# A graph network layer on one core: TensorE does layer 3 of the group behind ahead of layer 2 in every turn

**Profile.** One profiled execution on the slowest core, in us unless ns is written; L12 is line 12 of the kernel. 1 busy time (PEld: TensorE's weight loads), 2 busy tenths in 40 slices (PEclk: granted clock), 3 DMA queues, 4 the chain that ended last, 5 costly groups with the idle time before them and its releaser, 6 DMA issues.

```text
span 528.0 us, 14155 instructions
## 1 busy us (share of the span) xinstructions
PE 497.5 (94%) x3184; PEld 414.3 (78%) x3185; DVE 494.1 (94%) x2013; ACT 486.6 (92%) x1675; POOL 360.5 (68%) x408
## 2 busy tenths in 40 slices
PE   3599999999999999999999999999999999999980
PEld 2478888888888888888888877888888888888860
DVE  5899999999999999999999999999999999999951
ACT  2279999999999999999999999999999999999980
POOL 5547777777777777777777767777777777777541
PEclk9999999999999999999999999999999999999995
DMA  4456666666665665665656756666666666656211
GB/s 130 113 147 193 192 186 197 198 183 180 195 186 185 192 186 183 197 188 176 197 173 189 199 172 180 190 188 184 191 186 184 187 193 183 189 183 189 92 61 37
DMA packets 102173, 91.81 MB, mean 174 GB/s; under 512 B 13160, under 2 KB 89445, under 8 KB 102084
## 3 DMA queue, kind: packets, MB, share of 16 engines
q0 software_dynamic: 15760, 51.43, 30.1%
q1 hardware_dynamic: 86324, 39.41, 26.8%
HBM read 65.19 MB, written 25.60 MB: 172 GB/s over the span
## 4 chain that ended last, share of the span: by engine, by line
ACT 39%; PE 39%; issue 15%; DVE 3%; POOL 1%; ACTq 1%; DVEq 0%; POOLq 0%
ACT squares L575 13%; PE agg_ps L992 11%; ACT x_hat L524 8%; PE h_ps L1015 7%; PE y_ps L1025 6%; ACT x_hi L536 6%; PE h_ps L1005 4%; PE x_ps L978 4%; PE h_ps L1006 4%; ACT y_ps L567 4%; PE h_ps L1007 4%; ACT std L515 3%; ACT h L558 2%; ACT h L551 2%; ACT agg_hi L544 1%
## 5 line engine op out<-in xcount | busy, mean ns | idle before, releaser
L457 POOL TENSOR_TENSOR x_keep<-x_in,beta_all 128x512 f32<-128x512 f32 x98 | 124.9, 1275 | 102.5 <-DVE neg_mean L776 99.5
L992 PE MATMUL agg_ps<-one_hot,edges 128*128 128x88 f32 (+1 forms) x1176 | 144.8, 273 | 0.0
L1025 PEld LDWEIGHTS y_ps<-w3c,h 128*128 128x128 f32 x784 | 102.5, 191 | 48.5 <-issue 46.2
L992 PEld LDWEIGHTS agg_ps<-one_hot,edges 128*128 128x128 f32 x1176 | 140.3, 193 | 0.3 <-DVE one_hot L810 0.2
L287 POOL TENSOR_TENSOR result<-result,x_keep 128x512 f32<-128x512 f32 x97 | 123.4, 1272 | 10.4 <-DVE result L829 7.7
L829 DVE SCALAR_TENSOR_TENSOR result<-y_ps,rstd,gamma_all 128x128 f32<-128x128 f32 x392 | 110.4, 344 | 0.1
L1025 PE MATMUL y_ps<-w3c,h 128*128 128x128 f32 x784 | 103.4, 275 | 1.4 <-ACT y_ps L567 1.4
L1015 PE MATMUL h_ps<-h,w2s 128*128 128x512 f32 x196 | 104.2, 613 | 0.1
L575 ACT ACTIVATE squares<-y_ps 128x128 f32<-128x128 f32 x392 | 102.9, 290 | 0.0
L575 ACT ACTIVATION_READ_ACCUMULATOR squares<-y_ps 128x1 f32 x392 | 87.7, 224 | 0.0
L524 ACT ACTIVATE x_hat<-x_in,neg_mean,rstd 128x128 f32<-128x128 f32 x196 | 85.6, 490 | 0.0
(11 more groups left out here) (108 smaller groups left out, 732.9 us busy)
## 6 DMA issues: line engine op xcount, KB each, us to landing
edges<-in_edge_attr_dram SPq DMA_DIRECT2D x588, 64.0 KB, 2.7
x_in<-in_x_dram POOLq DMA_DIRECT2D x98, 256.0 KB, 4.1
out_dram<-result POOLq DMA_DIRECT2D x97, 256.0 KB, 2.6
dst_i<-in_dst_dram SPq DMA_DIRECT2D x1, 195.3 KB
out_dram<-result SPq DMA_DIRECT2D x1, 168.0 KB
w<-in_L_gnn_W_dram SPq DMA_DIRECT2D x2, 64.0 KB, 2.3
dst_win<-in_dst_dram,row_i POOLq DMA_INDIRECT x5, 2.6
w2s<-in_L_gnn_W_dram SPq DMA_DIRECT2D x1, 64.0 KB, 2.5
```

Of the source, the lines that this page charges most:

```text
L457: pool.tensor_tensor(kept(t), x_in[:, t.ring(X_BUFS), :].rearrange("p (r f) -> p r f", r=ROWS), beta_all[:, :].unsqueeze(1).to_broadcast([ ...
L992: last = pe.matmul(sums[:, :, q:q + n], edges[:, t.ring(EDGE_BUFS), w, :], hots[:, w, :, 0:n], start=True, stop=True)
L1025: last = pe.matmul(y[:, r * P:(r + 1) * P], h2[:, t.ring(PAIR), r * P:(r + 1) * P], w3c[:, :], start=False, stop=(r == ROWS - 1), skip_gro ...
```

**Starting point.**

| what | value |
|---|---|
| median of 3 runs | 529.97 us (529.09 to 530.06) |
| the profiled execution | 529.55 us, its span 528.0 us |
| TensorE (PE) busy | 497.5 us (94%) |
| VectorE (DVE) busy | 494.1 us (94%) |
| ScalarE (ACT) busy | 486.6 us (92%) |
| GpSimd (POOL) busy | 360.5 us (68%) |
| busy from 60 to 160 us | PE 100.00, ACT 99.35, DVE 98.25, POOL 72.97 us |
| granted TensorE clock from 60 to 160 us | 1.00 |
| chain that ended last | ACT 39%, PE 39%, issue 15% |

**Computes.**

```python
h = jnp.maximum(_layernorm(x, axis=-1), 0.0)
agg = jax.ops.segment_sum(edge_attr, edge_index[1], num_segments=N_NODES)
h = jnp.concatenate([h, agg], axis=-1)
h = jax.nn.relu(h @ W1 + b1)          # layer 1
h = jax.nn.relu(h @ W2 + b2)          # layer 2
h = h @ W3 + b3                       # layer 3
return x + _layer_norm(h, ln_gamma, ln_beta)
```

**Patch.** In every turn TensorE issues layer 3 of the group behind ahead of layer 2 of the turn's own group. Nothing else is touched.

```diff
@@ -1039,12 +1039,8 @@
                     if is_first(at(1)):
                         turn_dst(range(1, TILES), y_ps[1])
                         keep_clock_up(6)
-                    if is_last(at(0)):
-                        layer3(at(-1))
-                        layer2(at(0))
-                    else:
-                        layer2(at(0))
-                        layer3(at(-1))
+                    layer3(at(-1))
+                    layer2(at(0))
                     if is_first(at(0)):
                         pe.wait_ge(s_loc, 2)
                         own_y_ps()
```

**Forecast.** The prediction took ScalarE and TensorE as full in steady turns, with no slack on ScalarE for a delay. It added 0.72 us in each of 96 turns, 69 us, to 530 us: 599 us, range 591 to 607.

**Effect.** New time over old: 1.1481, so slower.

The changed kernel takes 608.07 us (median of 4 runs, 607.80 to 608.82), the kernel before 529.83 us beside it: ratio 1.1481, 95% interval 1.1464 to 1.1498. That is 78.2 us more. Slower was forecast, but 599 us in a range that ended at 607: 9 us too few. The profiled execution has a span of 606.6 us, at a mean granted clock of 0.990 (0.989 before).

What follows compares the result with a forecast made beforehand.

Steps and rivals of the forecast that it cites:

- That ScalarE has no slack, so that its delay comes back in every turn: ScalarE's steady turn of about 4.95 us: busy 99.35 of 100.00 us, so a delay of 0.72 us a turn is not absorbed.
- That the loop is placement, layer 3, layer 2, ScalarE's ReLU of layer 2 (L558) and on to the next placement: Steady turns: layer 3 waits for b3, layer 2 follows, then L558; 2.67 us from L567 to L558 in place of 1.95.
- The lengths of its steps, 2.67 us from the start of the placement to the start of L558: L567 to L558: placement 0.60 us, to layer 3 0.15, layer 3 0.82, layer 2 with drain 1.06, to ScalarE 0.04.
- That TensorE's granted clock might fall with the gaps: TensorE in steady turns: gaps over half a microsecond might lower its granted clock from 1.00 and cost more than counted; unpriced.
- The rival, ScalarE takes the delay out of slack and the time stays at 530 us: ScalarE's steady turn: b3's placement and other work slide ahead, slack takes the 0.72 us; 530 us, chance 0.03 within 0.2%.

**Why the prediction was right in direction and 9 us short.**

The main cause, shown: layer 3 adds into a tile in which ScalarE first places b3, and it places b3 in the middle of its turn. With layer 3 ahead, TensorE stands 0.66 us in each turn until that is done, layer 2 waits behind it, and ScalarE, which has no slack, then waits 0.71 us for layer 2's result. The turn goes from 4.95 to 5.77 us and the time from 529.8 to 608.1 us. With b3 placed a turn ahead, the same two orders of TensorE take 538.9 (layer 3 first) and 537.3 us: there the order costs 1.6 us, and 78.2 us with b3 in the middle of the turn. Neither part makes the whole loss alone: the old order with only the wait for b3 put ahead of layer 2 took 550.4 us, 20 us more than before. That b3 is there in time does not by itself make the order free: with b3 placed as the first step of ScalarE's turn TensorE never waited for it in the steady turns, and still the order cost 17.1 us (555.5 against 538.4), by another loop, told below.

- **That ScalarE has no slack, so that its delay comes back in every turn:** right. Between 60 and 160 us it was busy 99.35 of 100 us before. (The prediction gave its turn ten steps; the kernel has nine. The sum doesn't use the count.) After, the rest of its turn, from its ReLU of layer 2 to the next placement, was 3.00 us against 2.99. Nothing absorbed the delay. With the order kept and the placement moved one step earlier in ScalarE's turn, one step (0.48 us) left the loop and the turn fell to 5.29 us, the time to 562.1 us, where 561 had been worked out from this loop.
- **That the loop is placement, layer 3, layer 2, ScalarE's ReLU of layer 2 (L558) and on to the next placement:** right. The chain of the changed kernel goes through exactly these steps, and the waits stand at its two joints, 63.2 us ahead of layer 3 and 70.6 us ahead of L558.
- **The lengths of its steps, 2.67 us from the start of the placement to the start of L558:** here the prediction failed, by one term. Measured were 2.77 us: placement 0.60, to layer 3 0.14, layer 3 until layer 2 starts 0.97, layer 2 1.02, to ScalarE 0.04. Four terms came within 0.04 us. Layer 3 had been put at 0.82 us, the distance from its start to layer 1's start in the old order, and took 0.97. In that old order its first weight load runs early, under layer 2's products (kernel before):

```profile
302.14 0.19 PEld L1025 LDWEIGHTS y_ps<-w3c,h 128*128 128x128 f32 x1 [0.27 <-issue]
...
302.54 0.86 PEld L1025 LDWEIGHTS y_ps<-w3c,h 128*128 128x128 f32 x7 [0.21 <-issue]
```

That load stands 0.40 us ahead of layer 3's first product, and only the other seven fall into the 0.82 us. In the new order they are eight, even where nothing waits (the kernel with b3 placed first, in which layer 3 is L1021 and layer 2 L1011):

```profile
300.40 0.97 PEld L1021 LDWEIGHTS y_ps<-w3c,h 128*128 128x128 f32 x8
...
300.47 1.10 PE L1021 MATMUL y_ps<-w3c,h 128*128 128x128 f32 x8
...
301.40 1.02 PE L1011 MATMUL h_ps<-h,w2s 128*128 128x512 f32 x2
```

There the first load starts 0.07 us ahead of its product, and layer 2 starts 0.93 us after layer 3. So some 0.11 of the 0.15 us comes with layer 3's new place, behind the edge sums and ahead of layer 2, and some 0.04 with the wait (0.97). This split is read from the traces; why the first load runs so little ahead in the new place no run tested. Over all terms the sum is 0.10 us a turn short, and 96 x 0.10 = 10 us is the miss.
- **That TensorE's granted clock might fall with the gaps:** it didn't. It stayed at 1.00 in each stretch of 100 us from 60 to 560 us, the level of 2.4 GHz, with a gap of 0.66 us in every turn of 5.77 us.
- **The rival, ScalarE takes the delay out of slack and the time stays at 530 us:** refuted for this kernel, but the runs with b3 placed a turn ahead show a near relative of it. There layer 2 also stands behind layer 3, and ScalarE doesn't wait, as TensorE's turn settles earlier against ScalarE's. In the changed kernel the placement in the middle of ScalarE's turn stands against that: it ties layer 3, and with it layer 2, to a fixed point of the turn.

The Trainium skill, "TensorE: Matmul & The Clock Gate", in "Step-by-step: what each phase is for", says that TensorE can pull a weight load ahead of matmuls in flight, while "The MATMULs themselves stay in program order". The trace agrees on both: in the kernel before, the load at 302.14 stands 0.40 us ahead of its product, and in the changed kernel layer 2, whose input was ready (ScalarE's ReLU of layer 1 began at 299.51 and lasted 0.67 us, and layer 2 started at 302.27), did not pass the waiting layer 3.

Two more forecasts, made before experiments, missed in a similar way: each followed one loop, and another one or a filled gap set the time. For the new order with b3 placed as the first step of ScalarE's turn, 530 to 537 us had been forecast and 555.5 measured, because the placement then stood on another loop, over two turns and through VectorE (5.22 us a turn). For the old order with b3 placed first, 530 us had been forecast and 538.4 measured. There, as the traces are read, the placement had filled the time until TensorE's edge sums ended, to within 0.16 us.

**What to carry to other kernels.**

Before two stages of an in-order engine are swapped, list what each of them waits for and when in the turn that is made; the stage whose input comes late must not stand ahead of the one that a full engine waits for. The price is the length of the new loop less the turn, times the turns. Its steps are to be read from rows in which the stage has the neighbours that it will have, and waits if it will wait: behind layer 2 the distance of starts of layer 3 was 0.82 us and hid a weight load, in its new place it was 0.93, and 0.97 with the wait. A small filler, as the placement of b3 (0.60 us), can have a best place too: moving it to the front of ScalarE's turn or a turn ahead cost 8 and 7 us in the old order, where nobody waits for it in a steady turn.

**What the runs showed of the hardware.**

- TensorE idle for 0.66 us in every turn of 5.77 us kept its full granted clock (1.00 in all five stretches of 100 us from 60 to 560 us). The prediction had held the clock open as a risk.
- An instruction's wait can be invisible in the lists of waits. In the old order with b3 placed first, no wait of note stands ahead of ScalarE's copy of the edge sums, L544 (the list has 1.4 us in 350), yet it starts 0.04 us after the end of the edge sums in both turns looked at. It leaves no idle time, as the instruction before it, the ReLU of x (L536), has not ended earlier. What shows the wait is the distance of starts, 0.54 and 0.59 us from L536 to L544, against 0.48 from L536 to the next step in the kernel before.
